# The softplus correction moved off PSUM, and dt·x·B moved between two engines, in a Mamba-like block

### What does this kernel compute?

```python
dt = jax.nn.softplus(dt_x @ W_dt.T + b_dt)
A = -jnp.exp(A_log)
dA = jnp.exp(jnp.einsum('bld,dn->bldn', dt, A))
dBx = jnp.einsum('bld,bln,bld->bldn', dt, Bm, x)
def step(h, inp):
    dA_t, dBx_t, C_t = inp
    h = dA_t * h + dBx_t
    y_t = jnp.einsum('bdn,bn->bd', h, C_t)
    return (h, y_t)
```

### What was edited?

In batches 1 to 3 the correction of the softplus changes its form. Before, VectorE wrote (w + 1) - 1 and w minus that for each half into a PSUM bank, four instructions of 512 elements. Now ScalarE writes u = 1 + w into `log_w`, VectorE writes (u - 1) - w over `w_exp` in one instruction of 1024 elements, ScalarE takes ln(u) in place, and VectorE's two sums of each half read and write SBUF alone, without the bank. Batch 0 keeps the old form. The instructions also stand after other scans than before (5, 7 and 8 of a batch; 6, 8 and 9 in batch 0).

Of the quarters of dt·x·B, VectorE computed 7 in batch 0 and 4 in each other batch; now it computes 9, 0, 0 and 2. ScalarE computes the rest. In batch 0 the diagonal states are 5, 7, 9, 11, 13 and 15 in place of 4, 6, 8, 10, 12 and 14.

```diff
-    BY_DVE = ((2, 2, 2, 1) + (0,) * 12,) + ((1, 1, 1, 1) + (0,) * 12,) * 3
-    DIAG = (4, 6, 8, 10, 12, 14)
+    BY_DVE = ((2, 2, 2, 2, 1) + (0,) * 11,) + ((0,) * 16,) * 2 + ((1, 0, 1, 0) + (0,) * 12,)
+    DIAG = ((5, 7, 9, 11, 13, 15),) + ((4, 6, 8, 10, 12, 14),) * 3
...
+            def project_u(b):
+
+                act.wait_ge(pj_exp, b + 1)
+                act.wait_ge(pj_sum, KC * b)
+                nc.scalar.activation(log_w, w_exp[:], ACT.Identity, bias=1.0).then_inc(pj_w, 1)
+
             def project_ln(b):
...
+                if b == 0:
+                    act.wait_ge(pj_exp, 1)
+                    nc.scalar.activation(log_w, w_exp[:], ACT.Ln, bias=1.0).then_inc(pj_ln, 1)
+                else:
+                    act.wait_ge(pj_rest, KC + b)
+                    nc.scalar.activation(log_w, log_w, ACT.Ln).then_inc(pj_ln, 1)
...
+            def project_lost(b):
+
+                dve.wait_ge(pj_w, b)
+                nc.vector.scalar_tensor_tensor(out=w_exp[:], in0=log_w, scalar=1.0, in1=w_exp[:],
+                                               op0=ALU.subtract, op1=ALU.subtract).then_inc(pj_rest, 1)
+
             def project_dt(b, k):
...
-                nc.vector.tensor_tensor(pj_bank(b, k), log_w[:, k], pj_bank(b, k), ALU.add).then_inc(pj_sum, 1)
+                else:
+                    dve.wait_ge(pj_rest, KC + b)
+                    dve.wait_ge(pj_max, KC * (b + 1))
+                    total = log_w[:, k]
+                    nc.vector.tensor_tensor(total, total, w_exp[:, k], ALU.subtract).then_inc(pj_sum, 1)
                 dve.wait_ge(pj_sum, KC * b + k + 1)
-                nc.vector.tensor_tensor(dt_sb[:, k, seq(b)], pj_bank(b, k), dt_sb[:, k, seq(b)], ALU.add).then_inc(pj_dt, 1)
+                nc.vector.tensor_tensor(dt_sb[:, k, seq(b)], total, dt_sb[:, k, seq(b)], ALU.add).then_inc(pj_dt, 1)
...
-                    if more and n in (5 + late, 7 + late):
-                        project_w(b + 1, (n - 5) // 2)
-                    if more and n in (6 + late, 8 + late):
-                        project_dt(b + 1, (n - 6) // 2)
+                    if more and n == 5 + late:
+                        project_lost(b + 1)
+                    if more and n in (7 + late, 8 + late):
+                        project_dt(b + 1, n - 7 - late)
```

More of the change, by code:

```diff
@@ L51, in macaron_kernel @@
     STATES = BATCH * N
-    BY_DVE = ((2, 2, 2, 1) + (0,) * 12,) + ((1, 1, 1, 1) + (0,) * 12,) * 3
-    DIAG = (4, 6, 8, 10, 12, 14)
+    BY_DVE = ((2, 2, 2, 2, 1) + (0,) * 11,) + ((0,) * 16,) * 2 + ((1, 0, 1, 0) + (0,) * 12,)
+    DIAG = ((5, 7, 9, 11, 13, 15),) + ((4, 6, 8, 10, 12, 14),) * 3
+    BLOCKS = 6
     DIAGS = 2
-    BY_PE = [s for s in range(STATES) if s % N in DIAG]
-    PLAIN = [s for s in range(STATES) if s % N not in DIAG]
+    BY_PE = [s for s in range(STATES) if s % N in DIAG[s // N]]
+    PLAIN = [s for s in range(STATES) if s not in BY_PE]
     DRAINS = (9,)
@@ L70, in macaron_kernel @@
     c_dram = nc.dram_tensor("c_dram", [BATCH, N, L], F32, kind="Internal").ap()
-    diag_dram = nc.dram_tensor("diag_dram", [2, len(DIAG), P, LT, P], F32, kind="Internal").ap()
+    diag_dram = nc.dram_tensor("diag_dram", [2, BLOCKS, P, LT, P], F32, kind="Internal").ap()
     out_flat = out.rearrange("b l d -> (b l) d")
@@ L226, in macaron_kernel @@
         a_ready = sem("a_ready")
-        pj_all, pj_copy, pj_bt, pj_btc, pj_z, pj_abs, pj_max, pj_exp, pj_w, pj_rest, pj_ln, pj_sum, pj_dt, pj_tp, pj_dtx = (
-            sem(f"pj_{s}") for s in ("all", "copy", "bt", "btc", "z", "abs", "max", "exp", "w", "rest", "ln", "sum", "dt", "tp",
+        pj_all, pj_copy, pj_bt, pj_btc, pj_z, pj_abs, pj_max, pj_exp, pj_w, pj_lost, pj_rest, pj_ln, pj_sum, pj_dt, pj_tp, pj_dtx = (
+            sem(f"pj_{s}") for s in ("all", "copy", "bt", "btc", "z", "abs", "max", "exp", "w", "lost", "rest", "ln", "sum", "dt", "tp",
                                      "dtx"))
@@ L231, in macaron_kernel @@
         zero_set, diag_zero = sem("zero_set"), sem("diag_zero")
-        diag_b = [sem(f"diag_b{j}") for j in range(len(DIAG))]
+        diag_b = [sem(f"diag_b{j}") for j in range(BLOCKS)]
         diag_in = [sem(f"diag_in{u}") for u in range(DIAGS)]
@@ L347, in diag_clear @@
             def diag_clear(u):
-                for j in range(0, len(DIAG), 2):
+                for j in range(0, BLOCKS, 2):
                     sp.wait_ge(ff_yc, 6 + 5 * u + j)
@@ L356, in diag_write @@
                 if j == 0 and b < 2:
-                    sp.wait_ge(diag_zero, 16 * len(DIAG))
+                    sp.wait_ge(diag_zero, 16 * BLOCKS)
                 if j == 0 and b >= 2:
-                    last_load(len(DIAG) * (b - 1) - 1)
+                    last_load(BLOCKS * (b - 1) - 1)
                 tile = diag_dram[b % 2, j]
                 sp.dma_start(bass.AP(tensor=tile.tensor, offset=tile.offset, ap=[[LT * P + 1, P], [P, LT], [1, 1]]),
-                             b_t[:, b, :, DIAG[j]:DIAG[j] + 1], allow_slow_non_contiguous=True).then_inc(diag_b[j], 16)
+                             b_t[:, b, :, DIAG[b][j]:DIAG[b][j] + 1], allow_slow_non_contiguous=True).then_inc(diag_b[j], 16)
             def last_load(c):
@@ L369, in diag_load @@
             def diag_load(c):
-                b, j = divmod(c, len(DIAG))
+                b, j = divmod(c, BLOCKS)
                 sp.wait_ge(diag_b[j], 16 * (b + 1))
@@ L391, in _ @@
             rows_out(0)
-            AT = [max(t - 1, 4) for t in BY_PE]
+            AT = [t - 1 for t in BY_PE]
             for s in range(STATES):
@@ L397, in _ @@
                 if s == 3:
-                    for j in range(len(DIAG)):
+                    for j in range(BLOCKS):
                         diag_write(0, j)
@@ L622, in project_abs @@
                 if b > 0:
-                    act.wait_ge(pj_rest, KC * b)
+                    act.wait_ge(pj_sum, KC * b)
                 nc.scalar.activation(w_exp[:, k], pj_bank(b, k), ACT.Abs, bias=b_sb[:, k:k + 1]).then_inc(pj_abs, 1)
@@ L651, in outer @@
                 if s == 0:
-                    act.wait_ge(diag_zero, 16 * len(DIAG))
+                    act.wait_ge(diag_zero, 16 * BLOCKS)
                 if turned_before(s):
@@ L680, in scan @@
                         project_exp(1)
-                    if b == 0 and n == 6:
+                        project_u(1)
+                    if b == 0 and n == 7:
                         project_ln(1)
@@ L697, in scan @@
                         project_exp(b + 1)
-                    if 0 < b < BATCH - 1 and n == 4 + late:
+                        project_u(b + 1)
+                    if 0 < b < BATCH - 1 and n == 6:
                         project_ln(b + 1)
@@ L1339, in project_w @@
                     dve.wait_ge(pj_max, KC * (b + 1))
[L1340 to L1343, removed]
+                nc.vector.tensor_scalar(pj_bank(b, k), w_exp[:, k], 1.0, -1.0, ALU.add, ALU.add).then_inc(pj_lost, 1)
+                dve.wait_ge(pj_lost, k + 1)
                 nc.vector.tensor_tensor(pj_bank(b, k), w_exp[:, k], pj_bank(b, k), ALU.subtract).then_inc(pj_rest, 1)
+            def project_lost(b):
+                dve.wait_ge(pj_w, b)
+                nc.vector.scalar_tensor_tensor(out=w_exp[:], in0=log_w, scalar=1.0, in1=w_exp[:],
+                                               op0=ALU.subtract, op1=ALU.subtract).then_inc(pj_rest, 1)
             def project_dt(b, k):
                 dve.wait_ge(pj_ln, b + 1)
-                dve.wait_ge(pj_rest, KC * b + k + 1)
-                nc.vector.tensor_tensor(pj_bank(b, k), log_w[:, k], pj_bank(b, k), ALU.add).then_inc(pj_sum, 1)
+                if b == 0:
+                    dve.wait_ge(pj_rest, k + 1)
+                    total = pj_bank(b, k)
+                    nc.vector.tensor_tensor(total, log_w[:, k], pj_bank(b, k), ALU.add).then_inc(pj_sum, 1)
+                else:
[3 more added lines that the diff above has]
+                    nc.vector.tensor_tensor(total, total, w_exp[:, k], ALU.subtract).then_inc(pj_sum, 1)
                 dve.wait_ge(pj_sum, KC * b + k + 1)
-                nc.vector.tensor_tensor(dt_sb[:, k, seq(b)], pj_bank(b, k), dt_sb[:, k, seq(b)], ALU.add).then_inc(pj_dt, 1)
+                nc.vector.tensor_tensor(dt_sb[:, k, seq(b)], total, dt_sb[:, k, seq(b)], ALU.add).then_inc(pj_dt, 1)
             def project_dtx(b, h):
@@ L1367, in outer @@
                 if s == 0:
-                    dve.wait_ge(diag_zero, 16 * len(DIAG))
+                    dve.wait_ge(diag_zero, 16 * BLOCKS)
                 if turned_before(s):
```

### Where does the old version spend its time?

How to read it: one execution, slowest core, us unless ns; L and a number is a source line. 1 busy time by engine, 2 the same in 40 slices (tenths; PEclk the granted TensorE clock), 3 DMA queues, 4 the chain that set the end, 5 groups by cost and what they waited for, 6 DMA issues and landing times. The chain is left out here.

```text
span 447.0 us, 8398 instructions
## 1 busy us (share of the span) xinstructions
PE 406.1 (91%) x2732; PEld 282.7 (63%) x2732; DVE 352.6 (79%) x566; ACT 266.5 (60%) x488; POOL 281.1 (63%) x216
## 2 busy tenths in 40 slices
PE   6899899999896879899799999979999898899995
PEld 6447444444455769887798788969994556354452
DVE  5689676673689788999999999999888786567662
ACT  1310556553158689899989997978842110556552
POOL 7204256634246688997999799979781006577543
PEclk9899999999999999999999999999999999999999
DMA  8958126832624243465456424744410424334411
GB/s 261 380 182 247 38 67 193 285 140 94 189 77 44 76 118 94 98 140 136 120 116 131 142 97 124 116 161 113 137 63 0 166 90 137 97 115 134 112 55 47
DMA packets 52152, 57.37 MB, mean 128 GB/s; under 512 B 17417, under 2 KB 36685, under 8 KB 52112
## 3 DMA queue, kind: packets, MB, share of 16 engines
q1 hardware_dynamic: 47968, 46.31, 36.2%
q0 software_dynamic: 4144, 10.54, 8.0%
HBM read 41.66 MB, written 16.48 MB: 130 GB/s over the span
## 5 line engine op out<-in xcount | busy, mean ns | idle before, releaser
L514 POOL TENSOR_TENSOR gs<-hs,c_sb 128x1024 f32<-128x1024 f32 x63 | 148.4, 2375 | 24.7 <-DVE hs L1389 12.6
L1389 DVE TENSOR_TENSOR_SCAN hs<-da,bank 128x1024 f32<-128x1024 f32 x64 | 144.5, 2274 | 8.2 <-PE bank L1009 5.9
L642 ACT ACTIVATE da<-dt_sb,a_neg 128x511 f32<-128x511 f32 x128 | 84.2, 712 | 8.2 <-DVE hs L1389 6.9
L1026 PE MATMUL bank<-ident,gs 128*128 128x128 f32 x504 | 66.5, 276 | 3.2 <-POOL gs L514 1.9
L658 ACT ACTIVATE dbx_t<-dtx_t,h_sb 128x256 f32<-128x256 f32 x141 | 60.2, 497 | 1.6 <-DVE dtx_t L1358 1.4
L1026 PEld LDWEIGHTS bank<-ident,gs 128*128 128x128 f32 x504 | 57.3, 142 | 5.8 <-POOL gs L514 3.9
L1002 PE MATMUL bank<-ident,dbx_t 128*128 128x128 f32 x320 | 43.0, 278 | 10.0 <-DVE hs L1389 6.9
L851 PE MATMUL bank<-xnT,w_gu 128*128 128x512 f32 x112 | 51.2, 605 | 0.0
L468 POOL DMA_INDIRECT da<-rows,row_token x29 | 30.2, 1043 | 30.4 <-issue 30.1
L1002 PEld LDWEIGHTS bank<-ident,dbx_t 128*128 128x128 f32 x320 | 36.4, 143 | 14.4 <-DVE hs L1389 8.5
L579 ACT ACTIVATE th<-bank,da 128x256 f32<-128x256 f32 x36 | 17.0, 473 | 43.3 <-PE bank L890 30.4
(11 more groups left out here) (177 smaller groups left out, 798.9 us busy)
## 6 DMA issues: line engine op xcount, KB each, us to landing
c_sb<-c_dram SPq DMA_DIRECT2D x64, 256.0 KB, 3.4
rows<-xn_no SPq DMA_DIRECT2D x8, 516.0 KB, 5.4
diag_dram<-dbx_t SPq DMA_DIRECT2D x6, 512.0 KB
routing<-diag_dram SPq DMA_DIRECT2D x12, 256.0 KB, 3.7
slot_m<-diag_dram SPq DMA_DIRECT2D x12, 256.0 KB, 3.5
rows<-xn_no SPq DMA_DIRECT2D x1, 2064.0 KB, 9.1
x_sb<-in_x SPq DMA_DIRECT2D x4, 512.0 KB, 5.9
w_gu<-in_gate_w SPq DMA_DIRECT2D x2, 1024.0 KB, 9.8
```

The lines of the kernel that those rows point to most:

```text
L514: nc.gpsimd.tensor_tensor(gs[:, s % 2], hs[:, s % RING], c_sb[:, s % RING].unsqueeze(1).to_broadcast([P, KC, L]), ALU.mult).then_inc(sc_g, 1)
L642: nc.scalar.activation(da[:, s % RING, k, 1:L], dt_sb[:, k, seq(s // N)][:, 1:L], ACT.Exp, scale=a_neg[:, k, s % N:s % N + 1]).then_inc(sc ...
L1026: mm = nc.tensor.matmul(YA[k][:, i * P:(i + 1) * P], products[:, k, i * P:(i + 1) * P], ident[:], start=(s % N == 0 and i == 0), stop=(s % ...
L1389: nc.vector.tensor_tensor_scan(hs[:, s % RING].rearrange(flat), da[:, s % RING].rearrange(flat), DBX[s % 2][:, :, :].rearrange(flat), 0.0, ...
```

### What were the times without the change?

| engine | busy, whole span 447.0 us | busy, 191 to 239 us |
|---|---|---|
| TensorE (PE) | 406.1 us (91%) | 44.87 us |
| VectorE (DVE) | 352.6 us (79%) | 46.46 us |
| ScalarE (ACT) | 266.5 us (60%) | 43.59 us |
| GpSimd (POOL) | 281.1 us (63%) | 45.20 us |

### What happened to the run time?

The edit cost 1.3% of the run time.

The changed kernel takes 455.31 us (median of 10 runs, 453.11 to 457.99) against 449.0 us before (10 runs, 448.23 to 450.86): slower, ratio 1.0131, 95% interval 1.0105 to 1.0157. The profiled execution's span is 452.9 us against 447.0 us.

What follows compares the result with a forecast made beforehand. VectorE, busy 46.46 of 48 us, was taken to set the scan stage's pace. Contention of 15 to 18 us, less 7 us of VectorE work and about 1 us for batch 0, leaves 7 to 10: 457 us, range 448.5 to 464.

Steps and rivals of the forecast that it cites:

- one meeting in the old trace: Line 1418: first VectorE product, starting while GpSimd runs its product, takes 1253 ns; the second, alone, 677.
- what one slot of sums loses: Softplus sums: each slot loses about one GpSimd product, 2.37 us, because the next product comes in between the two sums.
- the whole contention at 15 to 18 us: New softplus: slots of sums plus 0 to 1.2 us per correction, 5 to 6 us per batch, 15 to 18 in all.
- the 7 us less VectorE work as 7 us less time: Batches 1 to 3: softplus saves 1.6 us each, ten quarters leaving VectorE 3.5 us; about 7 us less in all.
- the extra work: ScalarE takes 1 + w and the quarters, some 2.7 us more in batch 1, which was said still to fit.
- 1 us from batch 0's states: Batch 0: state 4 no longer needs the long diagonal product while VectorE is idle, a gain of about 1 us.
- the gains: The two savings subtracted from the contention: 7 us of VectorE work and about 1 us for batch 0.

### Why the prediction came out right, and where its sum was wrong

The prediction was 457 us, slower with a chance of 0.77; measured were 455.31 us against 449.0, ratio 1.0131.

**The main cause, as forecast.** The prediction read one meeting in the old trace: a VectorE product with both inputs in SBUF took 1253 ns beside a GpSimd product and 677 ns alone. It concluded that the new softplus, whose VectorE instructions take both inputs from SBUF, would stand still behind GpSimd's products. That is the main cause. When one input of each of these fifteen instructions came from PSUM instead (times zero, so that ln(1 + w) is left out of dt), at the same places and sizes and behind the same waits, they fell from 21.8 to 11.8 us and the kernel from 455.31 to 450.29 us. With the new softplus alone, without the moved quarters and diagonal states, it took 458.73 us, slower than the whole change. In the changed kernel's trace all six first sums end 0.54 to 0.56 us after the end of a GpSimd product.

The Trainium skill, "SBUF — State Buffer", section "Who interferes with whom", calls the port pair that the two engines share an exclusive lock, and says that a VectorE instruction with two SBUF inputs contends with a GpSimd instruction that reads SBUF. For the first sums and the corrections the trace agrees: a sum of 0.68 us took up to 2.57 us behind a product, and the tiles that GpSimd began meanwhile took 1.65 to 2.21 us instead of 1.23, ending 1.09 or 1.10 us after VectorE's instruction. The second sums are not shut out in the same way: they took 0.93 us instead of 0.69 beside the rest of a tile and ended before it. The measurement decides for this pair.

**The step that failed first: what one slot of sums loses.** The prediction put it at one whole product, 2.37 us, which would come in between the two sums, and the whole contention at 15 to 18 us. Measured against the kernel with PSUM operands, the correction lost 3 x (2320 - 1208) ns = 3.3 us, the first sum 6 x (1533 - 675) = 5.1 us, the second 6 x (932 - 692) = 1.4 us: 9.9 us, or 1.1 us in each slot of sums. What held a first sum up was the rest of a product already running, and the product that was to come in between was not there: in these slots GpSimd's next instruction is a normalised tile, beside which the second sum lost 0.24 us. The row of that tile, 1.23 us right behind a product, stood in the old trace; the order of GpSimd's program could have told.

**The step that failed second: the 7 us less VectorE work as 7 us less time.** It was read from busy time, 46.46 us of 48. The work did get less: by 3.4 us with the quarters, and by 4.7 us with the fifteen instructions without contention (11.8 us in place of 16.5). But the quarters and diagonal states alone left the kernel at 449.84 us, ratio 1.0001: 3.3 us came back as waits of VectorE for TensorE's adds, exp and ln. The whole saving, with the contention out of the way, gave 450.29 us, about 1 us above before (ratio 1.0039, 1.0008 to 1.0069) and not 7 below. ScalarE was called able to take the extra work, put at 2.7 us in batch 1; it was 3.0 us there (1.06 for 1 + w and four quarters of 497 ns), and VectorE waited 5.7 us in all for 1 + w and ln.

**The step that failed third: 1 us from batch 0's states.** With batch 0 changed alone the kernel took 448.84 us, ratio 0.9986 (0.9959 to 1.0013). The long diagonal product moved from state 4 to state 5, and the wait with it: 2.50 and 0.80 us became 1.58 and 1.76.

The total came within 2 us of the measured time because the misses cancelled, and that is luck. Counted in time, the contention was put at 15 to 18 us and cost about 5 (455.31 against 450.29), and the gains were put at 8 us and gave none. Two things the forecast lacked altogether. When VectorE was late in batch 1, first by a wait of 2.49 us for 1 + w and then by its correction, TensorE stood behind it for 3.83 us and was granted 0.50 of its clock (1.2 of 2.4 GHz) in the next 5 us. And the contention's 9.9 us cost only 4 to 5 us of time: against the kernel with PSUM operands VectorE's waits for ScalarE and TensorE shrank by 5.8 us.

**What stays open.** The kernel with PSUM operands is still about 1 us slower than before. In its trace that loss lies behind a wait of 2.50 us for ScalarE's ln in batch 2; how much of it is due to 1 + w, to the quarters beside it or to the new places of the instructions was not run apart. Moving the quarters and diagonal states took the kernel from 458.73 to 455.31 us beside the new softplus and changed nothing beside the old (449.84 us, ratio 1.0001). That they help only where VectorE is held up fits both numbers, but is not shown; the first rests on four runs from 456.36 to 460.54 us.

### What carries over to other kernels?

Before an elementwise instruction of VectorE is moved from a PSUM operand to two SBUF operands, look at what GpSimd runs at that moment: here a sum of 0.7 us took up to 2.57 us and a correction of 1.2 us up to 3.14 us, and fewer instructions meant more time. Where four engines are each busy for 90% of a stretch, take the busy time saved on one as an upper bound and look for the wait that ends next; here 3.4 us saved gave nothing. The loss of a collision is read from the order of the other engine's program: what comes behind the running instruction decides what the second one of a pair meets.

### What did the runs show of the hardware?

While a GpSimd product with two SBUF inputs (128x1024) runs, a VectorE instruction with two SBUF inputs makes no headway: all six first sums end 0.54 to 0.56 us after the product's end, all three corrections 1.08 us. With one of the two inputs in PSUM the same sizes take 675 to 692 and 1208 ns. It works the other way too: a GpSimd tensor_scalar of one tile (128x256) that begins while such a VectorE instruction runs ends 1.09 or 1.10 us after it, seven times out of seven. A second sum, which begins 0.03 us after the end of the first with the tile already begun, is different: it takes 932 ns instead of 692 and ends 0.13 us before the tile, so neither holds the other up to its end. Why this pair differs was not tried.

The smallest case of the other way: VectorE's correction of batch 1's softplus ran from 166.50 for 1.33 us, the last 1.08 us of it behind a product's end. A GpSimd instruction on four columns, 193 ns on average before, began meanwhile, took 1.05 us and ended at 167.89, with the correction's end at 167.83, as this timeline of GpSimd in the changed kernel shows:

```profile
166.84 1.05 POOL L446 TENSOR_SCALAR var_eps<-mv 128x4 f32<-128x4 f32 x1
```
